# Attention block: the exponential over 1024 keys at a time, and over all 2048 keys at once

**Profile.** How to read it: one execution, slowest core, us unless ns; L and a number is a source line. 1 busy time by engine, 2 the same in 40 slices (tenths; PEclk the granted TensorE clock), 3 DMA queues, 4 the chain that set the end, 5 groups by cost and what they waited for, 6 DMA issues and landing times. The chain is left out here.

```text
span 2843.8 us, 49715 instructions
## 1 busy us (share of the span) xinstructions
PE 2507.9 (88%) x15554; PEld 2210.0 (78%) x15554; DVE 2084.1 (73%) x3899; ACT 1790.9 (63%) x3191; POOL 525.3 (18%) x549
## 2 busy tenths in 40 slices
PE   3799999999999999999999999999679840889997
PEld 2689889988988988998898899889557630667776
DVE  5589789969978986996897799689578867642222
ACT  3578768868877885886788688678545531111110
POOL 0012202212220220221121022112112202240110
PEclk9899999999999999999999999999889975899999
DMA  8421202022131102212212120221144322130000
GB/s 319 150 75 24 80 25 84 17 91 80 21 96 63 33 18 84 82 22 94 69 28 67 35 83 21 92 75 25 46 163 164 135 116 70 39 90 1 30 30 15
DMA packets 113449, 202.69 MB, mean 71 GB/s; under 512 B 30320, under 2 KB 42128, under 8 KB 109968
## 3 DMA queue, kind: packets, MB, share of 16 engines
q1 hardware_dynamic: 99408, 163.52, 18.0%
q0 software_dynamic: 8960, 21.02, 2.7%
q10 hardware_dynamic: 4800, 14.68, 1.3%
HBM read 154.96 MB, written 44.22 MB: 70 GB/s over the span
## 5 line engine op out<-in xcount | busy, mean ns | idle before, releaser
L590 DVE TENSOR_TENSOR b_ptlo<-b_ps,b_pthi 128x512 fp32r<-128x512 f32 x1024 | 660.5, 685 | 74.9 <-ACT b_pthi L521 69.8
L521 ACT ACTIVATE b_pthi<-b_ps 128x512 fp32r<-128x512 f32 x1024 | 595.1, 597 | 136.9 <-PE b_ps L689 106.4
L689 PE MATMUL b_ps<-ident,b_probs 128*128 128x128 f32 x4096 | 592.5, 273 | 5.3 <-DVE b_ptlo L590 3.3
L704 PE MATMUL b_ps<-b_pthi,b_vs 128*128 128x256 f32 x2048 | 587.2, 312 | 7.3 <-DVE b_ptlo L590 7.3
L510 ACT ACTIVATE b_probs<-b_probs,b_lowest 128x1024 f32<-128x1024 f32 x512 | 585.2, 1143 | 12.3 <-DVE b_lowest L577 12.3
L704 PE MATMUL b_ps<-b_ptlo,b_vs 128*128 128x256 f32 x2048 | 521.1, 280 | 0.0
L689 PEld LDWEIGHTS b_ps<-ident,b_probs 128*128 128x128 f32 x4096 | 474.4, 140 | 43.2 <-DVE b_ptlo L590 6.7
L704 PEld LDWEIGHTS b_ps<-b_pthi,b_vs 128*128 128x128 f32 x2048 | 386.1, 189 | 17.1 <-DVE b_ptlo L590 10.6
L704 PEld LDWEIGHTS b_ps<-b_ptlo,b_vs 128*128 128x128 f32 x2048 | 388.2, 190 | 5.2
L577 DVE CUSTOM_DVE_ANT_0 b_probs<-b_ps,b_mask_add,b_lowest 128x1024 f32<-128x1024 f32 x256 | 327.6, 1280 | 43.8 <-DVE b_lowest L577 41.5
L669 PE MATMUL b_ps<-b_ks,b_qhi 128*128 128x512 f32 x1024 | 329.7, 403 | 8.7 <-DVE b_lowest L577 8.7
(11 more groups left out here) (178 smaller groups left out, 3699.0 us busy)
## 6 DMA issues: line engine op xcount, KB each, us to landing
raw<-ctxT SPq DMA_DIRECT2D x18, 1024.0 KB, 5.9
b_mask_in<-mask SPq DMA_DIRECT2D x64, 256.0 KB, 4.0
b_raw<-ctxT SPq DMA_DIRECT2D x16, 1024.0 KB, 7.0
w_hi_heads<-w_split SPq DMA_DIRECT2D x8, 1536.0 KB, 9.5
w_lo_heads<-w_split SPq DMA_DIRECT2D x8, 1536.0 KB, 12.9
c_o_raw<-attT SPq DMA_DIRECT2D x10, 1024.0 KB, 7.9
a_xin<-x SPq DMA_DIRECT2D x8, 1024.0 KB, 6.7
xnT<-a_xt ACTq DMA_DIRECT2D x8, 1024.0 KB, 4.2
```

The source lines that it names most:

```text
L521: act.activation(pthi[:, g % RING, :], ps[:, TB + g % TBANKS, :], ACT.Copy).then_inc(pt_hi, 1)
L590: dve.tensor_tensor(ptlo[:, g % RING, :], ps[:, TB + g % TBANKS, :], f32(pthi[:, g % RING, :]), ALU.subtract).then_inc(pt_lo, 1)
L689: last = pe.transpose(ps[:, TB + g % TBANKS, m * NB + nt * P:m * NB + (nt + 1) * P], probs[:, j % 2 * NT + nt, col:col + P], ident[:, :])
L704: last = pe.matmul(ps[:, OB, 0:NB], vs[:, 2 * d + m, j % HALF, :], pt[:, v % RING, m * NB:(m + 1) * NB], start=(d == 0 and m == 0 and pt i ...
```

**Old kernel.**

| | before |
|---|---|
| median of 3, us (lowest to highest) | 2842.28 (2841.37 to 2847.69) |
| profiled execution: its time, its span, us | 2845.4, 2843.8 |
| mean granted TensorE clock | 0.947 |
| busy share of the span, TensorE / VectorE / ScalarE / GpSimd | 88% / 73% / 63% / 18% |
| exponentials (L510), count, mean ns | 512, 1143 |

**Reference program.**

```python
q = (x @ Wq).reshape(B, N, H, D).transpose(0, 2, 1, 3)
kv = (context @ Wkv).reshape(B, M, 2, H, D).transpose(2, 0, 3, 1, 4)
k, v = (kv[0], kv[1])
attn = jnp.einsum('bhnd,bhmd->bhnm', q, k) * SCALE
attn = jnp.where(mask[:, None, :, :], attn, -jnp.inf)
attn = jax.nn.softmax(attn, axis=-1)
out = jnp.einsum('bhnm,bhmd->bhnd', attn, v)
...
x = x + _L0_xattn_ref(_layernorm(x, axis=-1), ctx_1024, mask_BxSxS2_bf1, ...)
x = x + _L0_ffn_ref(_layernorm(x, axis=-1), ...)
```

**Patch.** One activation takes the exponential of a row tile over all 2048 keys, with its sum in one column, where two took 1024 keys each. The first one (row tile 0 of block j+1) stands where the first quarter stood, behind the high part of step 2 and ahead of the copy of the output; the second stands where the fourth quarter stood, behind the high part of step 7. The positions of the second and third quarters hold none any more. The addition of the two partial sums and its semaphore are gone, and the reciprocal reads the sums. TensorE waited for three quarters of a block's exponential ahead of step 0 and for the fourth ahead of step 4; now it waits for both instructions ahead of step 0.

```diff
-        sums = sb("b_sums", [P, 2 * NT, 2])
-        total = sb("b_total", [P, NT])
+        sums = sb("b_sums", [P, 2 * NT])
...
-            def exp(it, j, e):
+            def exp(it, j, nt):
 
                 if not 0 <= j < BLOCKS:
                     return
-                nt, c = e // 2, e % 2
                 s = j % 2 * NT + nt
-                if c == 0:
-                    act.wait_ge(maxed, 2 + it * QK + 4 * j + 2 * nt + 2)
-                piece = probs[:, s, c * 1024:(c + 1) * 1024]
-                act.activation(piece, piece, ACT.Exp, bias=lowest[:, s, 1:2], scale=-1.0,
-                               accum_out=sums[:, s, c:c + 1]).then_inc(exped, 1)
+                act.wait_ge(maxed, 2 + it * QK + 4 * j + 2 * nt + 2)
+                act.activation(probs[:, s, :], probs[:, s, :], ACT.Exp, bias=lowest[:, s, 1:2], scale=-1.0,
+                               accum_out=sums[:, s:s + 1]).then_inc(exped, 1)
...
                         exp(it, j + 1, 0)
                         copy_out(it, j - 1)
                         turned_hi(it, j, 3)
-                        exp(it, j + 1, 1)
...
-                        exp(it, j + 1, 2)
                         turned_hi(it, j, 7)
-                        exp(it, j + 1, 3)
+                        exp(it, j + 1, 1)
                         turned_hi(it, j + 1, 0)
...
-                dve.wait_ge(exped, it * QK + 4 * j + 4)
-                dve.tensor_tensor(total[:, :], sums[:, s:s + NT, 0], sums[:, s:s + NT, 1],
-                                  ALU.add).then_inc(totalled, 1)
-                dve.wait_ge(totalled, it * BLOCKS + j + 1)
+                dve.wait_ge(exped, (it * BLOCKS + j + 1) * NT)
...
-                dve.reciprocal(recip[:, j % 2, :], total[:, :]).then_inc(inverted, 1)
+                dve.reciprocal(recip[:, j % 2, :], sums[:, s:s + NT]).then_inc(inverted, 1)
...
                 if d == 0:
 
-                    pe.wait_ge(exped, it * QK + 4 * j + 3)
-                if d == STEPS // 2:
-                    pe.wait_ge(exped, it * QK + 4 * j + 4)
+                    pe.wait_ge(exped, (it * BLOCKS + j + 1) * NT)
```

More of the change, by code:

```diff
@@ L309, in attend @@
         pv_done = sem("pv_done")
-        totalled, inverted = sem("totalled"), sem("inverted")
+        inverted = sem("inverted")
         r_out = [sem(f"r_out{i}") for i in range(2)]
```

**Estimate beforehand.** The prediction took TensorE to bound the steady blocks. Added waits of 210, 60 and 8 us sum to 278 us over the kernel before; with a little off for slack it gave 3110 us, range 3035 to 3160.

**Outcome.** New time over old: 1.0955, so slower.

| | before | after |
|---|---|---|
| median, us (lowest to highest) | 2842.22 (2841.37 to 2847.69) | 3115.15 (3112.46 to 3116.62) |
| span of the profiled execution, us | 2843.8 | 3115.0 |
| mean granted TensorE clock | 0.947 | 0.944 |
| ScalarE busy, us | 1790.9 | 1749.6 |

The ratio is 1.0955, with a 95% interval of 1.0936 to 1.0974: 272.9 us slower. Most of it is idle time of TensorE in the attention.

A forecast was written before the change was run, and what follows sets the result against it.

The forecast's parts named there:

- TensorE stands before step 0: Between blocks, step 0 awaits the whole second exponential behind step 7's high part: 1.75 us in 120 transitions, 210 us.
- second wait in each block: Longer first exponential delays step 3's high part, then VectorE's low parts; step 7, needing a free bank, 0.5 us later: 60 us.
- first block of a pass: The first block of each pass adds about 1 us, 8 us in all.
- TensorE sets the pace: Steady blocks: TensorE busy 99.59 of 100 us, so a wait before it is paid in full, ScalarE's saving is not.
- 0.05 us saved by each merging: On ScalarE, one exponential of 2048 takes about 2.24 us, some 0.05 us less than two of 1024.
- the forecast's own 1.1 us: First exponential holds ScalarE 1.1 us longer, so the high part of step 3 starts 0.9 us later.
- All transitions counted alike: The standstill before step 0 was put at 1.75 us in each of 15 transitions of 8 passes.
- slack: A little taken off the 278 us sum; VectorE, freed by the standstill, might catch up on the 60 us.
- The strongest way to the other side: ScalarE drifts ahead, second exponential done before step 0: only saved starts count, 2836 us; faster by over 0.2% given 0.02.

**Why the prediction of 3110 us was right, and which steps of it were off.**

The main cause, as forecast: the kernel became 273 us slower (2842 to 3115 us) since the second exponential of the next block, now whole, stands behind the high part of step 7 on ScalarE, while TensorE came to need it before the next step 0. With the output copy already moved ahead of the first exponential (3062.9 us), moving the second exponential ahead of the high part of step 7 as well, and changing nothing else, brought 2870.1 us: 193 us for one place in ScalarE's order. The coarser wait of TensorE has its share: with four exponentials of 1024 keys in the places of the changed kernel, step 0 came 0.74 us later after step 7 than before when it waited for the third of them, one behind that high part, and 1.87 us later when it waited for both behind it (3032.8 and 3186.7 us, one run each). In the kernel before, the fourth stood behind that high part too, but step 0 did not wait for it. That the instruction is one and not two is not the cause: four exponentials of 1024 keys, put in the same places with the same wait, took 3186.7 us, 72 us more than the merged ones.

Point by point, with the sum that the traces give:

| term | forecast | measured | in all |
|---|---|---|---|
| TensorE stands before step 0 | 1.75 us x 120 | 1.60 us x 112, 2.39 us x 8 | 198 us |
| second wait in each block | 0.5 us x 120 | 0.47 us x 112, 0.12 to 0.22 us x 8 | 54 us |
| first block of a pass | 1 us x 8 | 0.75 us x 8 | 6 us |
| TensorE at a lower clock after the long wait | none | 1.46 us x 8 (1.23 to 1.54) | 12 us |
| all other shifts | none | | 1 us |

The measured terms are means over all eight passes. Together they are 271 us, which is the difference of the two profiled spans (3115.0 - 2843.8 us). From one pass to the next it was 276.40 us where it had been 242.41 (medians of seven), and 8 x 33.99 is 272 us as well.

1. **TensorE sets the pace, so a wait before it is paid in full.** Right. It was busy 99.59 of 100 us in steady blocks, and 88 after; the block grew from 10.94 to 13.04 us, and only some 0.03 us of these 2.10 us lie outside the two waits.

2. **The chain step 7, high part, second exponential, next step 0.** Right in kind, and a little too long. The sum had the exponential at 2.24 us, drawn as a line through a copy of 512 elements out of PSUM (597 ns) and an exponential of 1024 within SBUF (1143 ns). It took 2000 ns. The forecast also let step 0 start as soon as the sum had been read; it started 0.12 us after that, which took back part of the error, and the term came out at 1.60 us where the forecast had 1.75. The two rows that the line was drawn through differ in more than their length: function, source and bias. The two exponentials alone give (2000 - 1143) / 1024 = 0.837 ns for one element and 286 ns for each instruction. The Trainium skill, ScalarE: Activation LUTs, Rules for kernel authors, budgets about 0.3 us for each activation with its bias in a column and about 0.83 ns for each element; the trace agrees, 1.15 and 2.00 us by an estimate from that rule against 1143 and 2000 ns measured. The forecast of 0.05 us saved by each merging, against the 286 ns of the two exponentials, was more than five times too small. What was saved lies inside a stall at both places: the wait before step 0 was 0.27 us shorter than with two quarters there, and the wait for the copy 0.20 us.

3. **The second wait, ascribed to the low parts and the free bank ahead of step 7.** Right in size, 0.5 us forecast against 0.47, and wrong in its mechanism: in the changed kernel step 7 never waited over 0.1 us for a low part. What waited was the first weighing of a block, which overwrites the output's bank and so needs the copy of the last block's output; that copy stands on ScalarE behind the first exponential. When the copy alone was put ahead of that exponential, with the high part of step 3 just as late, the time fell by 52 us, to 3062.9 us, and the idle time that ends with the copy fell from 26.7 to 0.9 us. The trace of the changed kernel bears it out by itself: the first block of a pass has no output to copy, and there steps 3 and 4 are 1.96 us from step 5, against 1.95 us before (means of eight). The chain that the forecast named was too long as well: the high part of step 3 came not 0.9 but 0.50 us later against steps 3 and 4 (1.37 us behind their start, where it had been 0.87), as the exponential was shorter and ScalarE had been idle for 0.34 us ahead of it. With that idle time the forecast's own 1.1 us would have made 0.76 us, and not 0.9.

4. **All transitions counted alike.** Missed. At the last transition of a pass no scores stand between step 7 and the next step 0, so the same chain leaves a gap of 2.26 us instead of 1.34 us. These rows of the changed kernel's timeline show it, and what followed:

```profile
358.84 0.65 PE L678 MATMUL b_ps<-ident,b_probs 128*128 128x128 f32 x4 [2.26 <-ACT b_probs L506]
...
361.24 0.80 PEld L678 LDWEIGHTS b_ps<-ident,b_probs 128*128 128x128 f32 x4
...
362.95 1.07 PEld L678 LDWEIGHTS b_ps<-ident,b_probs 128*128 128x128 f32 x8
```

From this step 0 (its weight load starts at 358.83) to steps 3 and 4 it is 362.95 - 358.83 = 4.12 us, where the same stretch had taken 2.76 us: 1.36 us more, beside the wait itself, and 1.46 us more on the mean of the eight passes. That the clock makes it is borne out by the kernel with the copy and the second exponential both moved ahead: its gap there is 0.51 us, the granted clock stays at 1.00, and the stretch takes 2.71 us.

5. **The sum.** The sum of the steps was 278 us over 2842, and the forecast took 10 us off for slack; measured were 273. Behind that agreement errors cancel: the exponential priced too long (1.75 against 1.60 us, 18 us over 120 transitions) and the second wait too high (60 against 54 us) were nearly made up for by what the sum lacked, the longer last gap (8 x (2.39 - 1.60) = 6 us) and the clock (12 us). That 3110 came within 5 us of 3115 is in part luck.

6. **The strongest way to the other side**, ScalarE ahead of TensorE so that the second exponential is done in time, did not come about, since the written order ties the exponential to the high part of step 7, which needs TensorE's step 7. The Trainium skill, PSUM — Partial Sum Buffer, Engine vs sequencer instructions, calls ScalarE's queue strictly first in, first out; the trace agrees, as the exponential starts at 1004.46, right behind the high part at 1003.96, though its input was complete at 1002.28 and ScalarE had been idle for 1.25 us before that high part.

**What to carry to other kernels.**

Merging two instructions saves their fixed cost (here 0.286 us) on the engine that runs them, but it also removes a place where other work could pass and a point at which a consumer could start. Where the consumer is the full engine, follow the chain from its last input to its next start in the timeline, and look at every other thing that stands behind the longer instruction: here a small copy of 0.76 us cost 52 us. If the merged instruction is wanted, put it where its inputs are first complete: two moved lines took this kernel from 3115 to 2870 us, still 0.9% behind the four quarters.

**What the runs showed of the hardware.**

TensorE's clock did not fall in steady blocks, where the gap was 1.34 us: its granted clock stood at 1.00 (2.4 GHz). After each of the eight gaps of 2.26 us, one in each pass, it ran for some 3.6 us mostly at 0.50 (1.2 GHz). Busy time and granted clock (the third number from the end) after the first gap, which ended at 358.84, in three steps of 2 us, and for 3.6 us after that of the last pass:

```profile
359.00:361.00 2.00, 2.00 (x15) 2.00 (x15) 0.69 (x1) 0.82 (x2) 0.00 (x0) 0.73 0.34 33
361.00:363.00 2.00, 2.00 (x11) 2.00 (x11) 0.69 (x1) 0.89 (x2) 0.00 (x0) 0.50 0.01 4
363.00:365.00 2.00, 1.93 (x15) 1.72 (x15) 0.85 (x2) 1.44 (x4) 0.72 (x1) 0.91 0.00 0
...
2296.00:2299.60 3.60, 3.60 (x23) 3.60 (x22) 1.75 (x3) 1.58 (x4) 0.00 (x0) 0.63 0.04 7
```

Over such 3.6 us the mean was 0.53 to 0.63 in all eight passes. The same place in the kernel before shows 1.00 in all eight. There the clock fell only once TensorE was working again, 0.3 to 1.2 us after the gap's end. With the output copy alone moved ahead, the gap was 2.26 us as well, and the clock fell between 1.2 us before its end and 0.4 us after it.

The length of the gap alone does not decide it. With four exponentials of 1024 keys in the places of the changed kernel and the finer wait, the gap at the last transition of a pass was 1.41 us in all eight passes: after five of them the granted clock stayed at 1.00 and the stretch from step 0 to steps 3 and 4 took 2.69 to 2.70 us, after the other three the clock fell to 0.50 and the stretch took 4.28 us. With all four awaited, the gaps of 1.63 us in steady blocks left the clock at 1.00.
